# Attention with 8-wide heads: the order of its steps, by query halves

## What was changed

Inside each group of heads the work goes by query halves: a set is (half, group), half 0 (queries 0 to 511) before half 1. Half 0 has three score units for each pair, one of them 256 columns wide for each head, and its two pairs alternate; half 1 has seven, also with one of 256 columns. There are 80 score units for 72, and 80 maxima fills (16 of them half filled) with 12 row transposes for 72 fills with 8. Each step issues its maxima fills ahead of its score unit. Fourteen items of the maxima stream come before the first score unit, and all twelve projection steps, now by halves of 512 columns and with queries in bank 6 and keys in bank 7, lie among them. `values` start at step 6, and each set's sums are copied, transposed and divided by themselves; half 0 of the output product is made within the last steps. The five filler matmuls of steps 8 to 12 are gone. The layer norm that follows takes the statistics of tokens 0 to 511 before the last sums.

```diff
-        mx0 = sb("mx0", [P, 2, 2, 9 * KT], F32)
+        mx0 = sb("mx0", [P, 2, 2, 2, 9 * TPC], F32)
...
+        SETS = [(c_, g_) for g_ in range(GROUPS) for c_ in range(2)]
+        NS0 = len(SETS)
+        FIRST_HALF, LAST_HALF = SETS[NS0 - 2][0], SETS[NS0 - 1][0]
+        UNITS0 = {0: [[(0, 0, 4)], [(1, 1, 3), (3, 3, 1)], [(2, 2, 2)]],
+                  1: [[(0, 4, 4)], [(1, 4, 4)], [(2, 4, 4)], [(3, 4, 4)], [(4, 4, 4)], [(5, 5, 3), (7, 7, 1)], [(6, 6, 2)]]}
+        NH0 = {c_: len(units_) for c_, units_ in UNITS0.items()}
+        SCORES = []
+        for s_, (c_, g_) in enumerate(SETS):
+            if c_ == 0:
+                SCORES += [(s_, hp_, h_) for h_ in range(NH0[0]) for hp_ in range(2)]
+            else:
+                SCORES += [(s_, hp_, h_) for hp_ in range(2) for h_ in range(NH0[1])]
+        ITEMS = len(SCORES)
+        UNIT_AT = [sum(NH0[c_] for c_, _ in SETS[:s_]) for s_ in range(NS0 + 1)]
...
+        LATE_FILLS = [([(5, 4, 1), (7, 6, 1)], 16, 18), ([(6, 4, 2), (7, 4, 2)], 25, 1),
+                      ([(4, 4, 1), (5, 5, 1), (6, 6, 1), (7, 7, 1)], 6, PITCH)]
+        FILLS0 = {1: [([(t_, 0, 4)], 2 + PITCH * (t_ - TPC), 1) for t_ in range(TPC, KT)] + LATE_FILLS,
+                  0: [([(t_ - TPC, k_ - TPC, nb_) for t_, k_, nb_ in segs_], at_, step_) for segs_, at_, step_ in LATE_FILLS]}
+
+        ROWS0 = [(s_, hps_) for s_, (c_, _) in enumerate(SETS) for hps_ in (((0, 1),) if c_ == 0 else ((0,), (1,)))]
+        ROW_OF = {(s_, hp_): r_ for r_, (s_, hps_) in enumerate(ROWS0) for hp_ in hps_}
+        MOVED = [sum(2 * 16 * len(hps_) for _, hps_ in ROWS0[:r_ + 1]) for r_ in range(len(ROWS0))]
         ROW_LAG = 2
...
+        STREAM, due_ = [], []
+        for s_, (c_, _) in enumerate(SETS):
+            for hp_ in range(2):
+                for i_ in range(len(FILLS0[c_])):
+                    STREAM.append(("fill", s_, hp_, i_))
+                    due_ = [(n_ - 1, r_) for n_, r_ in due_]
+                    if due_ and due_[0][0] == 0:
+                        STREAM.append(("rows", due_.pop(0)[1]))
+                    if i_ == len(FILLS0[c_]) - 1 and ROWS0[ROW_OF[s_, hp_]][1][-1] == hp_:
+                        due_.append((ROW_LAG, ROW_OF[s_, hp_]))
+        STREAM += [("rows", r_) for _, r_ in due_]
+        MAX_AHEAD = 14
+
+        RATE = []
+        for s_, (c_, _) in enumerate(SETS):
+            RATE += [1, 1, 2, 1, 2, 1] if c_ == 0 else [1, 1, 1, 1, 1, 1, 2] + [1] * 7
 
         def max_items(v):
...
+            first = MAX_AHEAD + sum(RATE[:v])
+            return range(min(first, len(STREAM)), min(first + RATE[v], len(STREAM)))
+
+        PROJECT = [(g_, w_, c_) for g_ in range(1, GROUPS) for c_ in range(2) for w_ in (WQ, WK)]
...
+        FIRST_VALUE, VALUE_LAG = 6, 1
         VALUES = {}
...
+        at_ = FIRST_VALUE - 1
+        for s_, h_, part_ in PARTS0:
+            two_ = s_ == NS0 - 1 and len(VALUES.get(at_, ())) == 1 and VALUES[at_][0][0] == s_
+            at_ = max(at_ + (not two_), unit_done(s_, h_) - 1 + VALUE_LAG)
+            VALUES.setdefault(min(at_, ITEMS), []).append((s_, h_, part_))
+        LAST_PART = {s_: max(v_ for v_, parts_ in VALUES.items() if any(p_[0] == s_ for p_ in parts_)) for s_ in range(NS0)}
+        SUMS = {LAST_PART[s_] + 1: s_ for s_ in range(NS0 - 1)}
+        PIECES = {LAST_PART[s_] + 3: s_ for s_ in range(NS0 - 1)}
+        EARLY = LAST_PART[NS0 - 2] + 3
+        AT_FEATURES0, AT_RESULTS0, AT_LOW0, AT_OUTPUT0, AT_ADD0 = EARLY + 1, EARLY + 2, EARLY + 3, EARLY + 4, EARLY + 5
...
         order0 = [("m", k) for k in range(MAX_AHEAD)]
         for v_ in range(ITEMS):
+            order0 += [("m", k) for k in max_items(v_)]
             order0 += [("s", v_)]
-            order0 += [("m", k) for k in max_items(v_)]
-            order0 += [("t", piece_at(v_))] if piece_at(v_) is not None else []
-        order0.append(("t", GROUPS - 1))
+            order0 += [("t", PIECES[v_])] if v_ in PIECES else []
+        order0.append(("t", NS0 - 1))
...
+            def project(g, w, c):
+                if (g, c) != (1, 0):
+                    pe.wait_ge(n.q if w == WQ else n.k, projected(g, c, w) - 1)
+                r = slice(c * CH, (c + 1) * CH)
+                three(pe, bank[6 + w], (qkH[:, w, g, :], qkL[:, w, g, :]), (uH[:, r], uL[:, r]),
+                      True, False, skip=True).then_inc(n.qk, 1)
+
+            def subtract(g, w, c):
+                pe.wait_ge(n.hiq if w == WQ else n.hik, projected(g, c, w))
+                nc.tensor.matmul(bank[6 + w], less[:, w, :], tmp0[:, w, c * CH:(c + 1) * CH],
+                                 start=False, stop=True, skip_group_check=True).then_inc(n.sub, 1)
...
+            def values(s, h, part):
+
+                c, g = SETS[s]
+                if part == 0:
+                    pe.wait_ge(n.exp, unit_done(s, h))
+                    pe.wait_ge(n.mask, MASKED[unit_done(s, h)])
+                if h == 0 and part == 0:
+                    if g == 0:
+                        pe.wait_ge(n.q, projected(GROUPS - 1, 1, WQ))
+                        pe.wait_ge(n.k, projected(GROUPS - 1, 1, WK))
+                    else:
+                        pe.wait_ge(n.o, SETS.index((c, g - 1)) + 1)
...
+            def projections(k):
+                if project_at(k) is not None:
+                    project(*project_at(k))
+                if k > 0 and project_at(k - 1) is not None:
+                    subtract(*project_at(k - 1))
+
+            project_first(WQ)
+            project_first(WK)
             project_v()
-            subtract(0, WQ)
-            subtract(0, WK)
+            subtract_first(WQ)
+            subtract_first(WK)
             for k in range(MAX_AHEAD):
                 maxima(k)
-                if k in PROJECT:
-                    project(*PROJECT[k])
-                if k - 2 in PROJECT:
-                    subtract(*PROJECT[k - 2])
+                projections(k)
             for v in range(ITEMS):
-                score(v)
                 for k in max_items(v):
                     maxima(k)
...
+                score(v)
+                for s, h, part in VALUES.get(v, ()):
+                    values(s, h, part)
+                if v in PIECES:
+                    tokens(PIECES[v])
+                if v == AT_FEATURES0:
+                    features(FIRST_HALF)
+                if v == AT_OUTPUT0:
+                    output(FIRST_HALF)
+            for s, h, part in VALUES[ITEMS]:
+                values(s, h, part)
+            tokens(NS0 - 1)
+            features(LAST_HALF)
+            output(LAST_HALF)
...
+            def high(g, w, c):
+                act.wait_ge(n.qk, 2 + PROJECT.index((g, w, c)) + 1)
+                nc.scalar.activation(tmp0[:, w, c * CH:(c + 1) * CH], bank[6 + w], ACT.Copy).then_inc(
+                    n.hiq if w == WQ else n.hik, 1)
+
+            def parts(g, w, c):
+                act.wait_ge(n.sub, 2 + PROJECT.index((g, w, c)) + 1)
+                cols = slice(c * CH, (c + 1) * CH)
                 if w == WQ:
-                    nc.scalar.activation(q0[:, g, :], b, ACT.Copy).then_inc(n.q, 1)
+                    nc.scalar.activation(q0[:, g, cols], bank[6 + w], ACT.Copy).then_inc(n.q, 1)
                 else:
-                    nc.scalar.activation(k0[:, g, :], b, ACT.Identity, bias=rows0[:, 2:3]).then_inc(n.k, 1)
+                    nc.scalar.activation(k0[:, g, cols], bank[6 + w], ACT.Identity, bias=rows0[:, 2:3]).then_inc(n.k, 1)
...
+            def keep_sums(s):
+
+                c, g = SETS[s]
+                act.wait_ge(n.pv, UNIT_AT[s + 1])
+                nc.scalar.activation(o0[:, g, c * CH:(c + 1) * CH], bank[6 + c], ACT.Copy).then_inc(n.o, 1)
 
             def probs(v):
 
-                b, h = divmod(v, NH)
-                g, hp = divmod(b, 2)
+                s, hp, h = SCORES[v]
+                c, g = SETS[s]
                 ring = PB if hp else PA
-                if NH * g + h >= ring:
-                    act.wait_ge(n.pv, NH * g + h - ring + 1)
+                if UNIT_AT[s] + h >= ring:
+                    act.wait_ge(n.pv, UNIT_AT[s] + h - ring + 1)
                 act.wait_ge(n.s, v + 1)
-                nc.scalar.activation(probs_of(g, hp, h).rearrange("p j n -> p (j n)"), slot0("s", v),
+                w_ = unit_width(c, h)
+                nc.scalar.activation(probs_of(s, hp, h)[:, :, 0:w_],
+                                     slot0("s", v).rearrange("p (j n) -> p j n", j=2)[:, :, 0:w_],
...
+            for k in range(len(PROJECT) + 1):
+                if project_at(k) is not None:
+                    high(*project_at(k))
+                if k > 0:
+                    parts(*project_at(k - 1))
             for v in range(ITEMS):
                 probs(v)
...
                 if v in SUMS:
                     keep_sums(SUMS[v])
-            act.wait_ge(n.last, 1)
-            last_sums()
-            results()
+                if v == AT_RESULTS0:
```

(171 more changed lines are left out.)

212 lines of the change are left out of this document (39 added, 173 removed).

## What the kernel has to compute

```python
x = x + 0.5 * _L0_ffn_ref(_layernorm(x), ...)
x = x + _L0_attn_ref(_layernorm(x), WQ, WK, WV, WO)      # the block that is changed
x = x + 0.5 * _L0_ffn_ref(_layernorm(x), ...)
...
def _L0_attn_ref(x, WQ, WK, WV, WO):
    Q, K, V = (einsum('bsd,hkd->bhsk', x, W) for W in (WQ, WK, WV))
    scores = einsum('bhqd,bhkd->bhqk', Q, K) / math.sqrt(d_k)
    scores = where(causal, scores, -inf)
    attn = einsum('bhqk,bhkv->bhqv', softmax(scores), V)
    return einsum('bhsv,hdv->bsd', attn, WO)
```

## Where the time went without the edit

| | before |
|---|---|
| median of three runs | 548.86 us |
| fastest run | 547.3 us |
| profiled execution, span of its slowest core (core 0) | 547.1 us |
| spans of all cores in it | 537.5 to 547.1 us |
| busy: TensorE matmul / VectorE / ScalarE / GpSimd | 491.3 / 358.3 / 324.8 / 185.6 us |
| VectorE maxima reductions (L1160), all 72 | 85.2 us |
| ScalarE exponentials (L1095), all 72 | 72.6 us |
| TensorE `values` (L981), 704 matmuls | 45.3 us |
| TensorE maxima products (L961), 336 matmuls | 29.7 us |
| TensorE score products (L936), 192 matmuls | 29.7 us |

### One profiled run, no edit

The page is one execution under the profiler, slowest core; times in us unless marked ns, Lnnn a source line. Parts: engine busy times, 40 slices in busy tenths (PEclk is TensorE's granted clock), DMA queues, the critical chain, the costliest instruction groups (busy, mean ns, idle before and its releaser), DMA issues.

```text
span 547.1 us, 11377 instructions; the slowest of 8 cores (537.5 to 547.1 us)
## 1 busy us (share of the span) xinstructions
PE 491.3 (90%) x4518; PEld 313.7 (57%) x4518; DVE 358.3 (65%) x978; ACT 324.8 (59%) x463; POOL 185.6 (34%) x235
## 2 busy tenths in 40 slices
PE   6999999888777999998979999899999967779876
PEld 3677777674222333333447777677768734456755
DVE  5856776676887887863168679562563677679553
ACT  3678588632457676757619877783165045747825
POOL 5365646500002222212203333338732127237400
PEclk9799999999887898979999999999999897879998
DMA  7722232111000000000000111100040022112000
GB/s 165 212 84 78 78 117 78 38 40 40 1 2 0 3 2 2 3 2 2 3 0 1 40 40 40 40 2 11 10 98 1 0 59 59 35 24 61 2 0 11
DMA packets 12246, 20.28 MB, mean 37 GB/s; under 512 B 3225, under 2 KB 6690, under 8 KB 12066
## 3 DMA queue, kind: packets, MB, share of 16 engines
q1 hardware_dynamic: 12194, 19.55, 12.9%
HBM read 12.04 MB, written 4.33 MB: 30 GB/s over the span
## 4 chain that ended last, share of the span: by engine, by line
PE 70%; DVE 16%; ACT 8%; issue 3%; DMA 2%; SPq 1%; DVEq 0%; ACTq 0%
PE psum L536 16%; PE psum L295 9%; PE psum L296 8%; PE psum L297 8%; PE psum L981 6%; PE psum L936 3%; PE psum L961 3%; ACT arena L1095 2%; DVE mx L1918 2%; DVE x L612 2%; PE psum L967 2%; DVE mx L1160 2%; DVE miss L1320 1%; PE psum L672 1%; PE psum L344 1%
## 5 line engine op out<-in xcount | busy, mean ns | idle before, releaser
L576 ACT ACTIVATE arena<-psum,b 128x1024 f32<-128x1024 f32 (+1 forms) x80 | 82.8, 1041 | 32.6 <-PE psum L297 32.0
L1160 DVE TENSOR_REDUCE mx<-psum 128x8 f32<-128x1024 f32 x72 | 85.2, 1220 | 18.7 <-PE psum L961 14.5
L1095 ACT ACTIVATE arena<-psum 128x1024 f32<-128x1024 f32 x72 | 72.6, 1024 | 30.4 <-PE psum L936 29.5
L454 POOL TENSOR_TENSOR arena<-arena 128x512 f16<-128x512 f32 x48 | 54.7, 1160 | 102.5 <-ACT arena L463 102.5
L536 PE MATMUL psum<-ws,arena 128*128 128x128 f32 x640 | 79.2, 278 | 4.0 <-DVE x L612 4.0
L536 PEld LDWEIGHTS psum<-ws,arena 128*128 128x128 f32 x640 | 76.2, 192 | 8.8 <-issue 5.9
L1137 POOL TENSOR_SCALAR_AFFINE_SELECT arena<-arena 128x256 f32<-128x256 f32 x64 | 26.1, 408 | 141.6 <-ACT arena L1095 141.6
L612 DVE SCALAR_TENSOR_TENSOR x<-psum,gw,x 128x128 f32<-128x128 f32 x144 | 39.0, 342 | 33.0 <-PE psum L536 24.6
L295 PE MATMUL psum<-uH,ws 128*128 128x512 f16 x128 | 49.5, 386 | 0.2 <-ACT arena L576 0.2
L296 PE MATMUL psum<-uH,ws 128*128 128x512 f16 x128 | 49.5, 387 | 0.0
L297 PE MATMUL psum<-uL,ws 128*128 128x512 f16 x128 | 49.3, 385 | 0.0
(11 more groups left out here) (316 smaller groups left out, 1102.5 us busy)
## 6 DMA issues: line engine op xcount, KB each, us to landing
kept<-ws SPq DMA_DIRECT2D x8, 512.0 KB, 2.9
ws<-kept SPq DMA_DIRECT2D x8, 512.0 KB, 3.4
arena<-arena SPq DMA_DIRECT2D x24, 128.0 KB, 2.3
arena<-in_W SPq DMA_DIRECT2D x6, 384.0 KB, 7.2
arena<-in_PJ SPq DMA_DIRECT2D x2, 512.0 KB, 5.5
ws<-in_W SPq DMA_DIRECT2D x6, 128.0 KB, 7.3
x<-in_x SPq DMA_DIRECT2D x2, 256.0 KB, 3.6
arena<-in_W SPq DMA_DIRECT2D x2, 256.0 KB, 3.7
```

The lines of the kernel that those rows point to most:

```text
L454: nc.gpsimd.tensor_tensor(fL[:, i % 2, r], fh[:, n % HB, r], fH[:, i % 2, r], ALU.subtract).then_inc(f.lo, 1)
L576: nc.scalar.activation(dst, pre, func, bias=bias).then_inc(f.act, 1)
L1095: nc.scalar.activation(probs_of(g, hp, h).rearrange("p j n -> p (j n)"), slot0("s", v), ACT.Exp, scale=float(DH0) ** -0.5).then_inc(n.exp, 1)
L1160: nc.vector.reduce_max(mx0[:, b % 2, :, at:at + 3 * step + 1:step], o_.rearrange("p (j s n) -> p j s n", j=2, n=P), AX_X).then_inc(n.mxd, 1)
```

## Timing with the edit

Change in run time: +4.0%.

The changed kernel takes 570.34 us (median of 4 runs, 567.87 to 579.44) where the kernel before, run beside it, takes 548.08 us. The ratio is 1.040, with a 95% interval of 1.0347 to 1.0453: 22 us slower. The ratios and intervals leave out executions in which cores of one die ran slower at a lower clock, as two did in the one of 579.44 us. The prediction was 551 us with 560 us as the upper bound.

What follows compares the result with a forecast made beforehand. No engine alone was taken to set the pace: TensorE, VectorE and ScalarE hold one another up. Losses of 5 + 5 + 4 us against some 10 of 17 us plus 2 gained gave 2 us slower, 551 us, range 541 to 560.

Steps and rivals of the forecast that it cites:

- First exponential 5 us later, by a chain of steps of 2.1 us: Before the first exponential: twelve chained half projections of about 2.1 us take 25 us, moving it from 160.9 to about 166.
- About four reductions (5 us) more left to do at the first exponential, and about 4 us more work of VectorE for the finer units: On VectorE: about four full reductions of 1.23 us still to do; eight more units and twelve stream items add about 4 us.
- Maxima ahead of the score keep VectorE fed, busy share 88%, 8 us gained: In the steps: maxima issued ahead of a waiting score raise VectorE's busy share from 80% to 88%, paying about 8 us.
- Values from step 6 fill the slack before 181 us, 4 us gained: After the first exponential: values started at step 6 fill the slack of 161 to 181 us, gaining about 4 us.
- Some 5 us of TensorE's work leave the steps, five fillers among it: Behind the first exponential: one projection and a half and five fillers leave the steps, some 5 us of TensorE.
- The end is 2.1 us shorter, by half 0 that is already through and by the statistics made early: At the end, 273.68 to 280.54 us: half 0 already through saves 1.3 us, statistics 0.8 us.
- The range to 560 us: Whole kernel: 541 to 560 us around 551; chances 0.12 faster by over 2%, 0.73 within 2%, 0.15 slower.

## Review

### Why the prediction was wrong

The main cause: in the attention TensorE stood idle longer and ran longer at half clock, and one shown source of this is the new order within a step, by which its score products wait for VectorE. Between the first exponential and the last reduction core 0 took 109.4 us for 88.5. TensorE was idle 15.2 us of it for 8.0, and busy 94.2 us for 80.5 with nearly the same products (936 matmuls for 921 in the records), at a granted clock of 0.81 for 0.88.

How much each part is worth was tried in the changed kernel, on the median core's time from first to last exponential, which the change had raised by 19.8 us (129.4 for 109.6). With the score product put back ahead of the maxima fills, and nothing else changed, it fell by 6.9 us and the kernel took 563.56 us for 570.34. With 46 filler matmuls, whose results nothing reads, in TensorE's gaps and nothing else changed, it fell by 7.4 us. With both it fell by 14.7 us, core 0's clock was 1.00, and the kernel took 557.5 us. The order is thus shown as one cause, of about 7 us. The low clock is shown to cost 7 us in the changed kernel, but not that the change brought all of it: it dropped five fillers and the test added 46, and the kernel before was itself at 0.88.

Point by point:

- *First exponential 5 us later, by a chain of steps of 2.1 us.* Right. The step took 2.00 to 2.09 us, and the distance from the first reduction grew from 21.2 to 25.6 us. With the score product first, the fillers, and the subtraction issued ahead of the next projection it was 22.5 us; without that last edit, 25.2.
- *About four reductions (5 us) more left to do at the first exponential, and about 4 us more work of VectorE for the finer units.* Right in size: 13 of the 80 reductions had started by then, for 17 of 72, and VectorE was busy 80.4 us for 69.3 between the first exponential and the last reduction on core 0, 11 us more for the 9 forecast.
- *Maxima ahead of the score keep VectorE fed, busy share 88%, 8 us gained.* This is the step that failed. VectorE's share of that stretch fell from 78% to 73%. With maxima first as the only edit to the kernel before, and fillers that held the clock at 1.00, it was 78% as well: the order did not feed VectorE better even there. With three slots and one fill in a step, a score product issued behind the maxima fill needs the slot of the fill one step back, whose reduction of 1.23 us is running or still waits; issued ahead of it, it needs one two steps back. The matmuls of the score products stood idle 9.3 us for reductions, where it had been 0.8 us. The sum knew of VectorE as the engine to feed and forgot that TensorE, held up in order, then feeds ScalarE late as well.
- *Values from step 6 fill the slack before 181 us, 4 us gained.* The gain did not come. From 161 to 181 us core 0 ran at a clock of 0.58 for 0.74, and ScalarE made 11 instructions for 16. TensorE was busy 3.1 of 6 us from 162 to 168 us, and from 168 to 180 us it was at 0.50 and busy 11.0 of 12 us. The values also leave two or three steps without any ahead of each set of the second half of the queries. No run moved the values alone, so what they did by themselves is not shown.
- *Some 5 us of TensorE's work leave the steps, five fillers among it.* The sum took a filler for cost alone. Here 46 more of them, with the score first, took 6 us off the time. The five were not put back by themselves.
- *The end is 2.1 us shorter, by half 0 that is already through and by the statistics made early.* Right in kind, and more: 3.6 us.
- *The range to 560 us.* The prediction named the clock of 0.74 from 161 to 181 us in the profile before, and priced nothing for it: the sum used durations as if the clock would stay where it was.

Why the slowest core matters: with maxima first as the only edit to the kernel before, six of eight cores lost 3.4 us between first and last exponential, and two lost 19 us, at a clock of 0.50 for 40 us. The kernel took 566.82 us for 548.41. With fillers ahead of the values added to it, no core's clock was below 0.91 from 180 to 200 or from 200 to 220 us, and the kernel took 549.02 us for 546.36, though its score products still waited 5.1 us for reductions on core 0 (0.8 us before any edit). Most of those 18 us are the half clock on the worst core.

The Trainium skill says in "TensorE: Matmul & The Clock Gate", Part 1, that the throttled clock is the default and activity releases it, with 1.2 and 2.4 GHz as the two levels. The trace shows the same two levels, half and full: mask products of 512 columns took 0.61 us for a pair at a clock of 1.00 and 1.04 us at 0.50, and the changed kernel's half-clock stretch from 168 to 180 us came behind 6 us in which TensorE was busy 3.1 us. It doesn't show that being busy is enough, if busy is read from this profile: one core was busy 40 of 40 us and stayed at 0.50.

What stays open: 5 us between first and last exponential (114.7 us with both edits for 109.6 before, although at a full clock for 0.88), which go with eight more units and twelve more items but were not tried apart; what the fillers would give the kernel before in its own order; whether the 2.7 us by which the first exponential came earlier with the projection chain loosened reach the end (555.41 us, a ratio of 1.0167 to the kernel before, where without this edit it was also 1.0167); and why one core falls to half clock and its neighbour, with the same program, does not.

### What to carry to other kernels

With a ring of few slots, write down for each product which earlier reader frees its slot, and how long ahead that reader was started: swapping two products of a step moves this by a whole step. Read the granted clock of a stage before pricing a change in it, and price an idle gap of TensorE twice, for itself and for the stretch at half clock that may follow. On several cores ask what the worst core will do, since an edit that costs a typical core 3 us cost the kernel 18.

### What the runs showed of the hardware that was not expected

TensorE stayed at half clock while the profile shows it 100% busy. In the kernel before with maxima first as its only edit, core 2 was busy 20.00 of 20 us in two stretches in a row (180 to 220 us) at 0.50, with 153 and 161 matmuls for 258 and 219 once fillers held the clock at 1.00. It was at 0.50 until 232 us. And 46 filler matmuls of 512 columns, a pair of which shows as 0.59 us, took 6 us off a kernel (the changed one with the score product first, 563.56 us) whose TensorE was already 86% busy between first exponential and last reduction.
